# Loading and splitting the second expert weights during the last units of an attention and mixture-of-experts kernel

**Profile.** The page is one execution under the profiler, slowest core; times in us unless marked ns, Lnnn a source line. Parts: engine busy times, 40 slices in busy tenths (PEclk is TensorE's granted clock), DMA queues, the critical chain, the costliest instruction groups (busy, mean ns, idle before and its releaser), DMA issues.

```text
span 664.0 us, 15039 instructions
## 1 busy us (share of the span) xinstructions
PE 573.7 (86%) x4471; PEld 538.6 (81%) x4471; DVE 509.9 (77%) x1747; ACT 298.6 (45%) x712; POOL 321.5 (48%) x444
## 2 busy tenths in 40 slices
PE   5667687899999899999989999744999999999784
PEld 3556676798998888999979989643999999998774
DVE  4668977788878778878779788643888888886677
ACT  2454354454454445444444544413555555553231
POOL 7222434554443643634535535660555555555464
PEclk9877987999999999999999999975999999999997
DMA  7314350021010121010110121145745555451983
GB/s 240 118 53 130 108 171 25 24 66 41 25 64 19 48 65 33 34 49 17 65 41 26 65 59 47 49 137 161 235 139 167 149 147 160 145 167 66 340 294 127
DMA packets 47444, 68.32 MB, mean 103 GB/s; under 512 B 6288, under 2 KB 34960, under 8 KB 47248
## 3 DMA queue, kind: packets, MB, share of 16 engines
q1 hardware_dynamic: 40848, 49.54, 24.6%
q0 software_dynamic: 6528, 17.90, 7.5%
HBM read 37.45 MB, written 31.02 MB: 103 GB/s over the span
## 4 chain that ended last, share of the span: by engine, by line
PE 62%; DVE 15%; issue 8%; POOL 6%; ACT 4%; SPq 3%; DMA 2%; DVEq 0%; POOLq 0%; ACTq 0%
PE bank L236 22%; PE probsT L236 17%; PE scores L236 8%; PE scores L769 3%; PE bank L800 3%; PE bank L789 2%; PE probsT L578 2%; POOL row_tab L1687 2%; DVE h L1320 1%; PE bank L565 1%; POOL y L1666 1%; PE bank L554 1%; DVE ny L1199 1%; DVE x L1176 1%; DVE th L1307 1%
## 5 line engine op out<-in xcount | busy, mean ns | idle before, releaser
L236 PE MATMUL bank<-yT,wG 128*128 128x256 f32 x858 | 112.7, 283 | 3.6 <-DVE h L1320 3.3
L236 PEld LDWEIGHTS bank<-yT,wG 128*128 128x128 f32 x858 | 104.7, 189 | 6.4 <-issue 5.8
L236 PE MATMUL probsT<-wE,rT 128*128 x432 | 83.2, 329 | 9.1 <-ACT rT L1050 9.1
L1785 POOL DMA_INDIRECT exp_tab<-eo,rows x72 | 71.0, 987 | 30.2 <-issue 26.2
L236 PEld LDWEIGHTS probsT<-wE,rT 128*128 128x128 f32 x432 | 70.2, 193 | 9.3 <-issue 9.3
L1687 POOL DMA_INDIRECT row_tab<-y,di x64 | 62.9, 983 | 17.2 <-issue 17.1
L1651 POOL TENSOR_TENSOR xT<-xg,xT 128x512 fp32r<-128x512 f32 x17 | 22.2, 1305 | 91.5 <-ACT xT L920 91.5
L236 PE MATMUL scores<-xT,qT 128*128 128x512 f32 (+2 forms) x288 | 64.5, 371 | 0.0
L236 PE MATMUL bank<-vp,pT 128*128 128x256 f32 x432 | 57.8, 285 | 4.1 <-DVE pT L1160 4.1
L1673 POOL TENSOR_TENSOR hT<-h,hT 128x256 fp32r<-128x256 f32 x65 | 48.0, 745 | 26.6 <-ACT hT L953 25.8
L236 PE MATMUL probsT<-wS,hT 128*128 128x256 f32 x390 | 52.6, 288 | 8.0 <-issue 8.0
(11 more groups left out here) (201 smaller groups left out, 1338.6 us busy)
## 6 DMA issues: line engine op xcount, KB each, us to landing
rows<-row_tab SPq DMA_DIRECT2D x72, 129.0 KB, 2.2
cx<-exp_tab SPq DMA_DIRECT2D x32, 256.0 KB, 5.4
x_in<-x SPq DMA_DIRECT2D x18, 256.0 KB, 2.9
xs_tab<-x SPq DMA_DIRECT2D x16, 256.0 KB, 2.2
acc<-xs_tab SPq DMA_DIRECT2D x16, 256.0 KB
out<-acc SPq DMA_DIRECT2D x16, 256.0 KB, 2.7
stage<-w SPq DMA_DIRECT2D x8, 352.0 KB, 3.3
yT_tab<-yT SPq DMA_DIRECT2D x3, 512.0 KB, 4.5
```

The source lines that it names most:

```text
L236: ins = pe.matmul(dst, lhs(a), rhs(b), start=first and n == 0, stop=last and n == 2)
L1785: pool.indirect_dma_start(out=exp_tab, out_offset=bass.IndirectOffsetOnAxis(ap=rows[:, u, :].bitcast(i32)[:, D:D + 1], axis=0), in_=eo[:, ...
```

**Old kernel.**

| | us |
|---|---|
| median of 3 runs (lowest, highest) | 665.7 (665.54, 666.31) |
| the profiled execution, its own time | 666.1 |
| its span | 664.0 |
| TensorE matmuls busy | 573.7 (86%) |
| weight loads busy | 538.6 (81%) |
| VectorE busy | 509.9 (77%) |
| GpSimd busy | 321.5 (48%) |
| ScalarE busy | 298.6 (45%) |

**Task.**

```python
x = x0                                       # (4, 1024, 256), float32
x = x + attn_block(layernorm(x))             # causal attention, one head of 256; returns out + its own input
x = x + ffn(layernorm(x))

def attn_block(xin):                         # xin is the normalized x
    xn = layernorm(xin) * gamma + beta
    q, k, v = xn @ Wq, xn @ Wk, xn @ Wv
    return softmax(causal(q @ k.T / 16)) @ v @ o_proj + xin

def ffn(y):                                  # 4096 tokens of 256
    shared = (silu_and_mul(y @ shared_gate_up_w.T) @ shared_down_w.T) * sigmoid(y @ shared_gate_w.T)   # inner 704
    weights, selected = top_k(softmax(y @ gate_w.T), 2)                                                # 8 experts
    for e in range(8):
        w_e = where(selected == e, weights, 0).sum(-1)
        combined += w_e[:, None] * (silu_and_mul(y @ w13[e].T) @ w2[e].T)                              # inner 176
    return shared + combined
```

**Modification.**

- The eight chunks of w2 get a semaphore each. The first four are staged as before; the other four are loaded into the input buffers x_in and xz as soon as the last pair's x1 is done, where before they were loaded into the first four's places between the row loads.
- ScalarE makes the high halves of chunks 4 and 5 before the tanh of the final slot's unit 2, and those of chunks 6 and 7 before the tanh of unit 3, instead of all four behind unit 5.
- The clearing of the unused part of the low halves moves from GpSimd to VectorE, behind the last shared sum and before the low halves of chunks 4 to 7.
- The slots no longer load, normalize, turn and project a pair behind the sixteenth.
- VectorE computes the ends of the regions and the last destinations before it finishes unit 2; TensorE turns the block table behind unit 5 instead of before it.
- The store of the last pair's sums goes between the row loads 5 and 6 (before 7 and 8), and each such store waits for the one before it in its buffer. The scratch of the table (tb, tbb, tw) gets its own room.

```diff
--- before.py
+++ after.py
@@ -158,6 +158,9 @@
     tab_e = place("tab_e", [1, NBLK], i32)
     tab_r = place("tab_r", [1, NBLK], i32)
     pad_i = place("pad_i", [1, NE], i32)
+    tb = place("tb", [P, NE], f32)
+    tbb = place("tbb", [P, NE - 1], f32)
+    tw = place("tw", [P, 4], f32)
     assert top[0] <= nc.sbuf_usable_end, (top[0], nc.sbuf_usable_end)
 
     base_h = base_ffn + 2 * KD * 2 * P * 4
@@ -183,10 +186,6 @@
     eh = later("eh", [P, 2, FP], f32, base_ffn)
     ehT = place("ehT", [P, 2, 2, 2, P], f32r, at=base_ffn)
     eo = place("eo", [P, EO, D], f32, at=base_x1)
-    at = [base_ffn + 16384]
-    tb = later("tb", [P, NE], f32, base_ffn + 24576)
-    tbb = later("tbb", [P, NE - 1], f32, base_ffn + 24576)
-    tw = later("tw", [P, 4], f32, base_ffn + 24576)
     cx = place("cx", [P, PARTS, 2, 2 * D], f32, at=base_kv)
     acc = place("acc", [P, NP, 2, D], f32, at=base_nx)
     yT_late = place("yT_late", [P, LATE, 2, KD, 2 * P], f32r, at=base_h)
@@ -302,13 +301,15 @@
         if n < N_W13:
             again = n >= TWICE and n % 3 == TWICE % 3
             return 3, f"w_loaded{n % 3}", 16 * (n // 3 + 1 + again)
-        return 4, f"w2_loaded{(n - N_W13) % 4}", 48 * ((n - N_W13) // 4 + 1)
+        return 8, f"w2_loaded{n - N_W13}", 48
 
     def staged(n):
 
         src, dst, width, p0, inner = chunks[n]
         rows_ = dst(0).shape[0]
-        first = n % 3 * F if n < N_W13 else (n - N_W13) % 4 * width
+        if n >= N_W13 + 4:
+            return (x_in, xz)[(n - N_W13) // 2 - 2][:, n % 2, :, :]
+        first = n % 3 * F if n < N_W13 else (n - N_W13) * width
         return stage[p0:p0 + rows_, first:first + width].rearrange("p (k n) -> p k n", n=inner)
 
     def halves(n, hl):
@@ -373,7 +374,8 @@
             def slot(b, j):
                 s = b * SLOTS + j
 
-                load_x((s + 2) % NP, j % 2, ("xz_done", s + 1))
+                if s + 2 < NP:
+                    load_x(s + 2, j % 2, ("xz_done", s + 1))
                 if not isinstance(s, int) or s >= 2:
                     store_xs(b, j)
                 if isinstance(s, int) and s == 0:
@@ -391,6 +393,7 @@
 
                 p2 = b * SLOTS + j - 2
                 row = first_row(p2)
+                wait(sp, f"xs_stored{j % 2}", 16 * (p2 // 2))
                 if p2 < LATE:
                     sp.wait_ge(sem("x1_done"), 2 * p2 + 2)
                 else:
@@ -402,6 +405,9 @@
                 for j in range(SLOTS):
                     slot(b, j)
             for n in range(N_W13, N_W13 + 4):
+                load_chunk(n)
+            sp.wait_ge(sem("x1_done"), 2 * NP)
+            for n in range(N_W13 + 4, NW):
                 load_chunk(n)
             store_xs(B, 0)
             sp.wait_ge(sem("pad_ready"), 1)
@@ -423,12 +429,10 @@
                 wait(sp, f"scattered{u}", i * 16)
                 sp.dma_start(rows[:, u, :].bitcast(i32), row_tab[ds(r, P), :]).then_inc(sem(f"rows_loaded{u}"), 16)
 
-            sp.wait_ge(sem("vlo_done"), NP + 1)
+            sp.wait_ge(sem("pv_done"), 2 * NP)
             for u in range(RING):
                 load_rows(u, u, 0)
-                if u in (3, 4, 5, 6):
-                    load_chunk(N_W13 + 1 + u)
-                if u == 7:
+                if u == 5:
                     store_xs(B, 1)
             for par in (0, 1):
                 sp.wait_ge(sem(f"xs_stored{par}"), 16 * (NP // 2))
@@ -584,9 +588,11 @@
                 s = b * SLOTS + j
                 wait(pe, "yT_done", s)
                 if last:
+                    wait(pe, "logits_read", s - 1)
+                elif s + 1 < NP:
+                    wait(pe, "xg_done", s + 2)
+                else:
                     wait(pe, "vlo_done", s + 1)
-                else:
-                    wait(pe, "xg_done", s + 2)
                 for k in range(KD):
                     pe.matmul(x_bank[0:20, 256:512], wR[:, k, :, :].rearrange("p h n -> p (h n)"), yT[:, 0, k, :],
                               start=k == 0, stop=False)
@@ -709,8 +715,9 @@
                     prefix(b, j)
                 if behind:
                     transpose_y(b, j)
+                if s + 1 < NP:
+                    transpose_x(b, j)
                 if not last:
-                    transpose_x(b, j)
                     if j >= 2:
                         transpose_p(b, j, 0)
                     qk(b, j, 1)
@@ -737,18 +744,19 @@
                     pe.wait_ge(sem("pexp_done"), 2 * NP)
                     pe.matmul(s_banks[0][:, 0:NE], ones[:, :], cum[:, (NP - 1) % 2, 2, :], start=True, stop=True
                               ).then_inc(sem("count_done"), 1)
-                if not last:
+                if s + 1 < NP:
                     q_proj(b, j)
                 if f >= 0:
                     unit(f, 4)
+                if f >= 0:
+                    unit(f, 5)
                 if last:
                     pe.wait_ge(sem("blocks_done"), 1)
                     pe.transpose(s_banks[0][0:1, P:2 * P], tw[:, 0:1], identf[:, :])
                     pe.transpose(s_banks[0][0:1, 2 * P:3 * P], tw[:, 3:4], identf[:, :]).then_inc(sem("table_tp"), 1)
-                if f >= 0:
-                    unit(f, 5)
                 if not last:
                     pv(b, j, 1)
+                if s + 1 < NP:
                     v_proj(b, j)
 
             for b in range(B):
@@ -976,12 +984,13 @@
                 if behind:
                     y_T(b, j)
                 if last:
-                    act.wait_ge(sem("vlo_done"), NP + 1)
+                    act.wait_ge(sem("pv_done"), 2 * NP)
                 if not last:
                     if j >= 2:
                         p_T(b, j, 0)
-                    x_gamma(b, j)
-                    x_hi(b, j)
+                    if s + 1 < NP:
+                        x_gamma(b, j)
+                        x_hi(b, j)
                     turn(s, 1)
                     exps(b, j, 1)
                 if behind:
@@ -1002,11 +1011,15 @@
                     h_hi(f, 1)
                 if last:
                     w2_turn(2, 4)
+                    w2_turn(4, 6)
                 if f >= 0:
                     unit_tanh(f, 2)
                     h_hi(f, 2)
+                if last:
+                    w2_turn(6, NE)
+                if f >= 0:
                     unit_tanh(f, 3)
-                if not last:
+                if s + 1 < NP:
                     q_hi(b, j)
                 if f >= 0:
                     h_hi(f, 3)
@@ -1014,9 +1027,7 @@
                     unit_tanh(f, 5)
                     h_hi(f, 4)
                     h_hi(f, 5)
-                if last:
-                    w2_turn(4, NE)
-                if not last:
+                if s + 1 < NP:
                     v_hi(b, j)
                 turn(s, 3)
 
@@ -1353,7 +1364,8 @@
                     shared_sum(f - 1, 0)
                 if j < 2:
                     pT_lo(b, j, 0, 0)
-                x_norm(b, j)
+                if s + 1 < NP:
+                    x_norm(b, j)
                 turn(s, 0)
                 if f >= 1:
                     if j < 2:
@@ -1392,8 +1404,10 @@
                         if f >= 0:
                             unit_b(f, u)
                         route_b(b, j, 2 * u + 3)
-                q_lo(b, j)
-                x_stats(b, j)
+                if s + 1 < NP:
+                    q_lo(b, j)
+                if s + 2 < NP:
+                    x_stats(b, j)
                 if behind:
                     route_b(b, j, 10)
                     if f >= 0:
@@ -1434,7 +1448,6 @@
 
                 link, _ = chained(dve, "tab_steps", 0, 0)
                 cnt, nb = tc[:, 0, :], tc[:, 1, :]
-                dve.wait_ge(sem("xz_done"), NP + 1)
                 link(ts(tci[:, :], cnt, float(P - 1), None, ALU.add))
                 link(ts(tci[:, :], tci[:, :], 7, None, ALU.logical_shift_right))
                 link(dve.tensor_copy(nb, tci[:, :]))
@@ -1480,7 +1493,6 @@
 
                 f = SOON - 1
                 y_norm(B, 0)
-                v_lo(B, -1)
                 y_rows(B, 0)
                 shared_sum(f - 1, 0)
                 shared_sum(f - 1, 1)
@@ -1495,10 +1507,10 @@
                 unit_b(f, 1)
                 route_b(B, 0, *range(9, 17))
                 unit_a(f, 2)
+                regions_end()
+                route_c(B, 1)
                 unit_b(f, 2)
-                route_c(B, 1)
                 unit_a(f, 3)
-                regions_end()
                 unit_b(f, 3)
                 block_table_a()
                 unit_a(f, 4)
@@ -1510,6 +1522,8 @@
                 last_lo(f)
                 shared_sum(f, 0)
                 shared_sum(f, 1)
+                zeros = w2s[64:P, 1, :, 1, :]
+                dve.memset(zeros.bitcast(f32), 0.0)
                 for n in range(N_W13 + 4, NW):
                     w2_lo(n)
 
@@ -1694,10 +1708,6 @@
                 for n in range(N_W13 + first, N_W13 + end):
```

(10 more changed lines are left out.)

**Estimate beforehand.** The prediction took one TensorE gap, from the last shared sum (447.3 us) to the first expert product (458.17 us), as the bound. Its terms, 8 - 0.5 + 2 + 3 - 1 = 11.5 us saved, gave 654.2 us, range 650.0 to 659.5 us.

**Effect.** Faster: a run takes 1.3% less time than it did.

| | before | after |
|---|---|---|
| median (lowest, highest), us | 665.7 (665.06, 666.37), 5 runs | 658.37 (655.47, 659.59), 5 runs |
| the profiled execution, us | 666.1 | 655.47 |
| its span, us | 664.0 | 653.7 |
| TensorE matmuls busy, us | 573.7 (86%) | 570.0 (87%) |

The medians differ by 7.3 us. The ratio of the fast runs is 0.9866, with a 95% interval of 0.9841 to 0.9892, some 9 us less.

What follows compares the result with a forecast made beforehand.

Steps and rivals of the forecast that it cites:

- The main cause: Between the last shared sum and the first expert product: loading all eight weights early removes about 8 us of TensorE's gap.
- The clock behind the gap: First three expert blocks: with a short gap, 2 us of the roughly 3 us lost to the slower clock are saved.
- VectorE's low halves there: In the gap before the first expert product: VectorE's added clearing and four remaining low halves take back 0.5 us.
- The work for a pair behind the last: Last attention slot: dropping the query and value projections and the copies around them saves 3 us, TensorE being nearly full.
- The final slot: Before the down projection: four splits before the tanh of units 2 and 3, and the table's head, delay it about 1 us.
- The wait before the table's transposes: Final slot, before the transpose at 436.55 us: turning the table behind the units removes this wait; no separate size given.

**Why the prediction was right in its main cause and too low by 4 us.**

**The main cause.** The change takes away a wait of ScalarE for weight loads that stood between the last shared sum and the first expert product. That distance fell from 10.85 us to 2.28 us. With only the weight part undone (late loads, splits at their old place) it was 9.76 us and the kernel took 664.87 us, ratio 0.9975 to before, where the whole change had 0.9841 beside it. With the loads early but the splits back behind the last unit of the final slot (unit 5) it was 2.29 us and 656.91 us: early loads are what counts, not the splits' new place. The prediction had this term as 8 us; it is 8.57 us. The mechanism is one of order. In the kernel before (row transposes, the last chunk's loads, the third of the four splits):

```profile
448.45 0.61 PE L769 MATMUL scores<-ident,rows 128*128 128x128 f16 x8 [2.05 <-issue]
...
454.06 1.37 SPq L354 DMA_DIRECT2D stage<-w  x3
...
454.30 0.63 ACT L1027 ACTIVATE w2s<-stage 128x512 fp32r<-128x512 f32 x1 [1.93 <-DMA stage<-w]
```

ScalarE copies the turned rows only after the splits in front of them in its program. The four chunks were issued some 2.5 us apart, each behind a row load (446.45, 449.00, 451.53 and 454.06 us), and each split started 2.7 to 2.9 us behind its issue. The profile shows no wait of the queue between them, so the place of the loads among the row loads set the pace. The Trainium skill ("TensorE: Matmul & The Clock Gate", section "Architectural detail: the array is 16× 32×32, not 1× 128×128") states that ScalarE and VectorE take their instructions strictly first in, first out; the traces agree, the row copy starting at 457.45 us right behind the split of 456.91 us though the row transposes had run from 448.45 us on.

**The clock behind the gap, and VectorE's low halves there.** The prediction had 2 us back from the clock and 0.5 us lost to VectorE. From the first expert product to the fifth it took 9.60 us before and 8.18 us after, so the two together gave 1.4 us where 1.5 us were forecast. That the pair comes out so well is luck, as both sizes were off: four blocks at the steady pace take 8.08 us, so before no more than 1.5 us could be won back, and after only 0.1 us is lost. VectorE's clearing (1.76 us) and its low halves made TensorE wait 0.99 us once, but almost nothing of it stayed. The move of the clearing was not run alone.

**The work for a pair behind the last.** Predicted: 3 us, nearly all of the 3.2 us of matmuls. Measured: the final slot's first unit starts 1.94 us earlier (34.75 us behind the last attention slot's first score product, before 36.69 us). This is the term that was oversized most. With this work put back into the changed kernel the first unit started 1.96 us later, the shared sum 2.1 us later, the fifth expert product 3.6 us later, and the ratio to before was 0.9888 against 0.9841 beside it (an earlier set of the changed kernel had 0.9866, so the times tell the two barely apart). So it is worth 2 us directly, and in that one trace another 1.5 us because the first expert blocks then fell into a stretch at the lower clock (granted 0.73). Matmul time overstates the direct part because TensorE got idle time in its place: 0.71 us before the last attention slot's down projection (412.02 us) and 0.28 us before one of its units (405.76 us), where it had none before.

**The final slot.** The prediction took 1 us off because four splits stand before two tanh and the table's head (the first steps of the block table on VectorE) before a unit. From the first unit to the sum's end the stretch grew from 26.28 to 27.74 us. To see why, each trace is cut at the start of the down projection:

| kernel | first unit's own time, us | first unit to down projection, us | down projection to sum's end, us |
|---|---|---|---|
| before | 1.56 | 19.78 | 6.50 |
| the change | 2.44 | 21.17 | 6.57 |
| the change, once more | 1.57 | 20.54 | 7.12 |
| work for a pair behind the last put back | 1.56 | 20.53 | 7.38 |
| early loads, splits behind unit 5 | 2.41 | 20.54 | 6.85 |
| late loads, splits behind unit 5 | 2.39 | 20.73 | 6.79 |
| old order of the table's steps, splits among the units | 2.68 | 23.05 | 7.12 |

Among traces whose first unit ran at the full clock (1.56 and 1.57 us), the change delays the down projection by 0.76 us, close to the 1 us predicted. Where it ran slowly, having the splits among the units costs 0.4 to 0.6 us (21.17 against 20.54 and 20.73 us), so they are most of it. The rest of the growth, 0.6 to 0.7 us in each trace of the changed kernel, goes with the lower clock, which the prediction did not count here: 0.63 us by a slow first unit in one trace, 0.6 us in the down projection in the other (granted clock 0.69 from 440 to 450 us, 0.81 before). Two things in this step were wrong all the same. The wait before the table's transposes did not go away, it fell from 4.08 to 2.69 us and now stands behind unit 5. And the moves of the table's steps, taken together, are no cost: with their old order put back while the splits stay among the units, unit 5 waits 5.56 us for the table and the down projection starts 1.9 to 2.5 us later than in the two traces of the change. Neither of the two moves was run alone, nor the old order without splits among the units, so their single worth stays open.

**The sum.** In the traces the terms give 8.6 + 1.4 + 1.9 - 1.5, or 10.5 us with rounding, against 11.5 us predicted, and the spans differ by 10.3 us (664.0 and 653.7 us). The first medians differ by 7.3 us only, but measured again beside 17 runs of the kernel before they were 656.19 and 666.77 us, 10.6 us apart. So of the 4 us between the prediction and the median of 658.37 us, about 1 us is gain that it put too high, and most of the other 3 us is the spread of the kernel's executions: ten of them took 654.5 to 659.6 us, and the profiled one of the first five was the fastest. Of two traces of the changed kernel, 2.7 us apart in span, 1.9 us arose before the last attention slot, where the opening 40 us ran at a granted clock of 1.00 and 0.85 in one and 0.90 and 0.76 in the other, and none in the part that was changed. That other executions lost time in the same way is likely: the five with a span up to 655.2 us have a mean granted clock of 0.958 or more, the five longer ones 0.956 or less. Only two of the ten were traced.

**What to carry to other kernels.**

When an engine's copy stands behind work that waits for a transfer, move the transfer, and look for buffers that died early enough to take it; the place of the work itself may hardly matter (0.35 us at the end of the shared sum here). Count removed matmuls by when the next stage could start without them (1.94 us here), not by their own length (3.2 us). And compare traces from a common event close to the change, and more than one trace of each kernel: absolute times in two traces of one kernel differed by 1.9 us at the point where the changed part begins, and a stretch of it by 0.6 us with the clock.

**What the runs showed of the hardware.**

The same program, executed twice, had its stretches at the lower of the two clocks (1.2 and 2.4 GHz) in different places. From 420 to 430 us the granted clock was 0.84 in one trace and 1.00 in the other, and the final slot's first unit took 2.44 and 1.57 us; from 440 to 450 us it was 0.82 and 0.69, and the second group of 15 matmuls of the down projection took 1.94 and 2.21 us. The Trainium skill ("TensorE: Matmul & The Clock Gate", section "Part 1: The HAM clock gate (the "warmup" mystery)") states that, in sustained matmul activity, the point where the clock goes up varies from run to run. These traces show the slow stretches moving in the middle of a kernel, so one profile does not show what an edit does to the clock.

A clearing of 64 x 2048 words took 1.76 us on VectorE (in the changed kernel) and 1.80 us on GpSimd (in the kernel before), nearly the same, so moving it freed GpSimd without making the clearing faster.
